# In the latent attention VectorE takes the low half of the transposed probabilities and the reciprocal one step late, behind the next step's maximum

## The diff under test

On VectorE the low half of `ptr` and the reciprocal move out of their places in the list of step n. A function `probs_low(n - 1)` does those of the step before, right behind the maximum of step n. Nothing else moves; the other engines' programs stay as they were.

```diff
+            def probs_low(n):
+
+                if 2 <= n < NB * G1 + 2:
+                    x = ("ptr", (n - 2) // NB, (n - 2) % NB)
+                    dst = ptw[(n - 2) % 4]
+                    low(dst[:, 1, :, :].rearrange("p k n -> p (k n)"), x, ptw_high, n - 1,
+                        dst[:, 0, :, :].rearrange("p k n -> p (k n)"))
+                if n < NB * G1:
+                    u = 16 * (n % 4)
+                    dve.wait_ge(*emptied(("sc", n // NB, n % NB)))
+                    dve.reciprocal(mxs[:, u + 4:u + 6], mxs[:, u + 2:u + 4]).then_inc(recip_made, 1)
+
             for n in range(STEPS):
                 u = 16 * (n % 4)
+                if n < NB * G1:
+                    x = ("sc", n // NB, n % NB)
+                    dve.wait_ge(*full(x))
+                    dve.tensor_reduce(mxs[:, u:u + 2], psum(x)[:, :].rearrange("p (i k) -> p i k", i=2),
+                                      AX_X, ALU.max, negate=True).then_inc(max_made, 1)
+                if n > 0:
+                    probs_low(n - 1)
                 for x in attention_step(n):
-                    if x[0] == "sc":
-                        dve.wait_ge(*full(x))
-                        dve.tensor_reduce(...).then_inc(max_made, 1)
-                    elif x[0] == "ptr":
-                        b = x[2]
-                        low(ptw[b % 4][:, 1, :, :].rearrange("p k n -> p (k n)"), x, ptw_high, n - 1,
-                            ptw[b % 4][:, 0, :, :].rearrange("p k n -> p (k n)"))
-                        if n < NB * G1:
-                            dve.wait_ge(*emptied(("sc", n // NB, n % NB)))
-                            dve.reciprocal(mxs[:, u + 4:u + 6], mxs[:, u + 2:u + 4]).then_inc(recip_made, 1)
-                    elif x[0] == "cc":
+                    if x[0] == "cc":
...
-                    else:
+                    elif x[0] not in ("sc", "ptr"):
                         fold_low1(x)
...
-                if n < 2:
-                    dve.wait_ge(*emptied(("sc", 0, n)))
-                    dve.reciprocal(mxs[:, u + 4:u + 6], mxs[:, u + 2:u + 4]).then_inc(recip_made, 1)
```

More of the change, by code:

```diff
@@ L1652, in lag_matrices @@
                                   over(lag2[:, s, c, :].bitcast(F32), P), ALU.mult).then_inc(lag_tiles, 1)
+            def probs_low(n):
[8 more added lines that the diff above has]
+                    dve.reciprocal(mxs[:, u + 4:u + 6], mxs[:, u + 2:u + 4]).then_inc(recip_made, 1)
             for n in range(STEPS):
                 u = 16 * (n % 4)
-                for x in attention_step(n):
-                    if x[0] == "sc":
-                        dve.wait_ge(*full(x))
-                        dve.tensor_reduce(mxs[:, u:u + 2], psum(x)[:, :].rearrange("p (i k) -> p i k", i=2),
-                                          AX_X, ALU.max, negate=True).then_inc(max_made, 1)
-                    elif x[0] == "ptr":
-                        b = x[2]
-                        low(ptw[b % 4][:, 1, :, :].rearrange("p k n -> p (k n)"), x, ptw_high, n - 1,
-                            ptw[b % 4][:, 0, :, :].rearrange("p k n -> p (k n)"))
-                        if n < NB * G1:
-                            dve.wait_ge(*emptied(("sc", n // NB, n % NB)))
-                            dve.reciprocal(mxs[:, u + 4:u + 6], mxs[:, u + 2:u + 4]).then_inc(recip_made, 1)
-                    elif x[0] == "cc":
+                if n < NB * G1:
[5 more added lines that the diff above has]
+                    probs_low(n - 1)
+                for x in attention_step(n):
+                    if x[0] == "cc":
                         g, t = x[1:]
```

## The program it belongs to

```python
x = x + _L0_xattn_ref(...); x = x + _L0_attn_ref(...); x = x + _L0_ffn_ref(...)
x = x + _L1_xattn_ref(_layernorm(x), ctx_512, Wq, w_kc_q, w_kc_kv, W_qr, W_kr, Wo)   # this one
x = x + _L1_attn_ref(...); x = x + _L1_ffn_ref(...)

def _L1_xattn_ref(hidden_q, kv_c, ...):      # b = 2, s = 256, l = 256, H = 16
    q_big = einsum('bshk,hkq->bshq', (hidden_q @ Wq.T).reshape(b, s, H, K), w_kc_q)
    q_r = einsum('bshq,hqr->bhsr', q_big, W_qr)
    k_r = einsum('bld,hdr->bhlr', kv_rope, W_kr)
    attn = softmax(einsum('bhsr,bhlr->bhsl', q_r, k_r))
    ctx_c = einsum('bhsl,bld->bhsd', attn, kv_rope)
    return einsum('bhsd,hkd->bshk', ctx_c, w_kc_kv).reshape(b, s, H * K) @ Wo.T
```

## Baseline

| what | value |
|---|---|
| time, median of 3 runs | 600.25 us (598.81 to 602.45) |
| the profiled execution's own time | 597.97 us |
| its span in the trace | 595.8 us |
| granted TensorE clock, mean | 0.983 |
| busy: TensorE matmul / VectorE / ScalarE / GpSimd | 542.0 (91%) / 354.5 (59%) / 270.0 (45%) / 156.9 (26%) us |
| first to last maximum of the latent attention (L1659) | 227.2 to 373.7 us |
| VectorE low half of the transposed probabilities (L1316, PTW) | x32, 690 ns each; 47.0 us idle before them, until ScalarE's high half (L1013) |
| GpSimd scaling (L1877) | x64, two a block, 482 ns each |

### Its profile

One profiled execution on the slowest core, in us unless ns is written; L12 is line 12 of the kernel. 1 busy time (PEld: TensorE's weight loads), 2 busy tenths in 40 slices (PEclk: granted clock), 3 DMA queues, 4 the chain that ended last, 5 costly groups with the idle time before them and its releaser, 6 DMA issues.

```text
span 595.8 us, 7531 instructions
## 1 busy us (share of the span) xinstructions
PE 542.0 (91%) x2802; PEld 430.5 (72%) x2802; DVE 354.5 (59%) x725; ACT 270.0 (45%) x500; POOL 156.9 (26%) x182
## 2 busy tenths in 40 slices
PE   6789999989999998999999898859498999989997
PEld 3556666767788867888888786749476777767775
DVE  5486379878889975654654665871736434444410
ACT  4855303178964346543544535223216545563300
POOL 5500200220754051221121133306020242784000
PEclk9999999999999999999999999968799999999999
DMA  9430133070060305104200203001003322110000
GB/s 348 171 141 2 52 161 141 1 281 3 0 274 2 151 0 191 49 1 150 89 2 1 88 1 110 25 0 50 0 1 156 150 102 98 48 50 1 1 36 36
DMA packets 7380, 47.08 MB, mean 79 GB/s; under 512 B 816, under 2 KB 1072, under 8 KB 4272
## 3 DMA queue, kind: packets, MB, share of 16 engines
q1 hardware_dynamic: 7344, 46.59, 20.7%
HBM read 45.54 MB, written 1.05 MB: 78 GB/s over the span
## 4 chain that ended last, share of the span: by engine, by line
PE 60%; DVE 21%; ACT 11%; issue 4%; POOL 3%; DMA 1%; SPq 0%; DVEq 0%; ACTq 0%
PE bank L460 12%; PE bank L462 11%; PE bank L461 11%; PE bank L542 4%; DVE STG L1756 2%; PE bank L970 2%; PE bank L968 2%; PE bank L969 2%; PE bank L471 2%; PE bank L786 2%; PE bank L710 1%; PE bank L689 1%; PE bank L749 1%; POOL STG L1845 1%; PE bank L532 1%
## 5 line engine op out<-in xcount | busy, mean ns | idle before, releaser
L1877 POOL TENSOR_SCALAR PW<-PW,CONST 128x256 f32<-128x256 f32 x64 | 30.0, 482 | 122.8 <-DVE CONST L1667 112.7
L1816 POOL TENSOR_TENSOR RING<-STG,RING 128x512 fp32r<-128x512 f32 (+1 forms) x33 | 39.5, 1227 | 77.3 <-ACT RING L1253 77.3
L1316 DVE TENSOR_TENSOR PTW<-bank,PTW 128x512 fp32r<-128x512 f32 x32 | 22.1, 690 | 47.0 <-ACT PTW L1013 47.0
L1756 DVE TENSOR_TENSOR STG<-STG,bank 128x512 f32<-128x512 f32 x33 | 22.5, 683 | 36.2 <-ACT STG L1281 36.0
L1226 ACT ACTIVATE PW<-bank,CONST 128x256 f32<-128x256 f32 x32 | 15.2, 475 | 56.1 <-DVE CONST L1659 56.0
L460 PE MATMUL bank<-XT,RING 128*128 128x512 f32 x88 | 35.3, 402 | 4.8 <-POOL RING L1816 2.9
L1845 POOL TENSOR_SCALAR STG<-STG,CONST 128x512 f32<-128x512 f32 x24 | 19.2, 819 | 76.3 <-DVE CONST L1486 76.3
L461 PE MATMUL bank<-XT,RING 128*128 128x512 f32 x88 | 34.3, 390 | 0.0
L462 PE MATMUL bank<-XT,RING 128*128 128x512 f32 x88 | 34.3, 390 | 0.0
L661 PE MATMUL bank<-FCT,XT 128*128 128x512 f32 x128 | 30.6, 393 | 1.9 <-DVE XT L1316 1.9
L460 PE MATMUL bank<-WO,CC 128*128 128x512 f32 x64 | 27.1, 423 | 4.8 <-DVE CC L1316 2.5
(11 more groups left out here) (305 smaller groups left out, 1563.6 us busy)
## 6 DMA issues: line engine op xcount, KB each, us to landing
STG<-in_queries SPq DMA_DIRECT2D x4, 2176.0 KB, 8.5
STG<-in_mlp SPq DMA_DIRECT2D x11, 704.0 KB, 4.1
STG<-in_values SPq DMA_DIRECT2D x4, 1280.0 KB, 6.8
STG<-in_fc SPq DMA_DIRECT2D x4, 1024.0 KB, 5.8
STG<-in_pj SPq DMA_DIRECT2D x4, 1024.0 KB, 5.0
STG<-in_fold_qk SPq DMA_DIRECT2D x1, 2048.0 KB, 11.7
STG<-in_fold_vo SPq DMA_DIRECT2D x1, 2048.0 KB, 7.6
WDF<-in_wd SPq DMA_DIRECT2D x2, 1024.0 KB, 6.9
```

The lines of the kernel that those rows point to most:

```text
L1316: dve.tensor_tensor(dst, psum(x)[:, :] if src is None else src, high.bitcast(F32), ALU.subtract).then_inc(*freed(x))
L1756: dve.tensor_tensor(hh[k % 2], sg[k % 2], bank[bank_of[x] + 1][:, :], ALU.mult).then_inc(*freed(x))
L1816: last = pool.tensor_tensor(dst[:, s], raw[:, s], high[:, s].bitcast(F32), ALU.subtract)
L1877: last = pool.tensor_scalar(pw[:, b % 4, i, :], pw[:, b % 4, i, :], mxs[:, u + 4 + i:u + 5 + i], 1.0, ALU.mult, ALU.mult)
```

## Timing with the edit

Slower: a run takes 1.7% more time than it did.

The changed kernel takes 611.27 us (median of 4, 609.73 to 611.71) against 600.71 for the kernel before, a ratio of 1.0172 with a 95% interval of 1.0135 to 1.0209. It is slower, by 7 to 11 us.

What follows compares the result with a forecast made beforehand. TensorE was taken to bound most of the stage, so VectorE's order could shorten only places where TensorE idles. The terms -3.5 + 1.5 + 1.0 + 1.0 summed to about 0, giving 600.0 us, 8 times in 10 between 595.8 and 604.0.

Steps and rivals of the forecast that it cites:

- about 3.5 us would come back between 360 and 380 us: Where VectorE's order sets the pace, about 3.8 us of TensorE's idle time stands; 3 to 4 us back, called 3.5.
- in step 13 a query tile would stall 1.5 us: Step 13: `qp` needs the bank of step 12's `ptr`, freed one maximum later; about 1.5 us lost where TensorE was full.
- steps 21 to 24 would lose 1 us net: Around steps 21 to 24 the same stall eats the saved wait, and step 23 has little cover; about 1 us net lost.
- the end would lose 1 us: At the end the last `ptr` low half falls behind the lag matrix of 1.22 us, about 1 us later.
- The early steps: Steps 2, 3 and 5, among the short steps where the reciprocal might hold up the transpose, 1 us each.
- the forecast's slower way to end (about 604 us): Reciprocal holds up the transpose in short steps 2, 3, 5, 23, 31, 1 us each; slower by over 0.5%: chance 0.23.
- The range: Whole kernel: 595.8 to 604.0 us, 8 times in 10; fast end about 595.5 from 1.6 + 3.8 us back, stalls hidden.

Runs made afterwards that it cites:

- the repeat: The changed kernel measured once more, unaltered, against the kernel before: 608.91 us (median of 4) against 601.50 (median of 16), ratio 1.0127.

## Afterwards

### Why the prediction was wrong

600.0 us was forecast, within 595.8 to 604.0, as a gain of 3.5 us and three losses of 1.5, 1.0 and 1.0; 611.27 was measured. The main cause is that the reciprocal and the low half of the probabilities, one step late, arrive after TensorE wants them. From the first transpose of the probabilities to the first transpose after the attention (below, "the attention") the changed kernel takes 174.6 us instead of 166.8, and a second pair of traces repeats both within 0.1 us. With only the low half late the attention takes 168.6 us (603.00 for the kernel), with only the reciprocal late 171.4 (605.03 for the kernel); the kernel before took 601.50 beside them and the fully changed one 608.91. Losses and gains by place are read from how far each block's transpose lags behind that of the kernel before.

- *That about 3.5 us would come back between 360 and 380 us, because VectorE no longer idles 1.56 us before the low half.* This term failed first: 1.12 us came back. TensorE's waits for VectorE there, 1.42 and 2.34 us in the kernel before, did shrink to 0.32 in all, but behind a new wait of 2.12 us for GpSimd's scaled probabilities, by which TensorE came later. With the reciprocal in its own step and only the low half late the same stretch still won no more than 1.17 us. VectorE hardly got faster, since its wait moved to the next instruction that needs ScalarE. In ScalarE's order the copy of the high half of the weight fold (`WO`) stands behind the two exponentials and the copy of the probabilities and ends at 380.46, so VectorE waits for it instead. In VectorE's timeline of the changed kernel the next maximum comes 3.34 us after the last:

```profile
377.76 0.68 DVE L1671 TENSOR_REDUCE CONST<-bank 128x2 f32<-128x512 f32 x1
378.36 0.68 DVE L1316 TENSOR_TENSOR PTW<-bank,PTW 128x512 fp32r<-128x512 f32 x1
378.96 0.15 DVE L1664 RECIPROCAL CONST<-CONST 128x2 f32<-128x2 f32 x1
380.49 0.69 DVE L1316 TENSOR_TENSOR WO<-bank,WO 128x512 fp32r<-128x512 f32 x1 [1.38 <-ACT WO L1013]
381.10 0.68 DVE L1671 TENSOR_REDUCE CONST<-bank 128x2 f32<-128x512 f32 x1
```

  In the kernel before it came after 3.52 us, with the same fold and no wait at it, because the low half's wait had covered ScalarE's copy:

```profile
366.08 0.68 DVE L1659 TENSOR_REDUCE CONST<-bank 128x2 f32<-128x512 f32 x1
368.33 0.69 DVE L1316 TENSOR_TENSOR PTW<-bank,PTW 128x512 fp32r<-128x512 f32 x1 [1.56 <-ACT PTW L1013]
368.94 0.16 DVE L1667 RECIPROCAL CONST<-CONST 128x2 f32<-128x2 f32 x1
369.01 0.67 DVE L1316 TENSOR_TENSOR WO<-bank,WO 128x512 fp32r<-128x512 f32 x1
369.60 0.68 DVE L1659 TENSOR_REDUCE CONST<-bank 128x2 f32<-128x512 f32 x1
```

  Over the three steps before the last maximum VectorE takes 13.17 us instead of 13.47.
- *That in step 13 a query tile would stall 1.5 us for the bank that the late low half of the step before frees.* The wait was 1.53 us, as reckoned. But the rule holds for every tile that lies eight places behind a late one, and step 14 added another 0.55: 2.32 us in all. With the low halves of steps 12 and 20 alone back in place the waits moved one step on, to 1.98 us each, and nothing was won (174.4 us for the attention).
- *That steps 21 to 24 would lose 1 us net.* They lost 3.39. The bank wait of 1.54 and the wait of 1.83 for the scaled probabilities replaced the 1.63 of before, as said, but behind the first the granted clock fell to 0.71 from 340 to 345 us. Block 20's transpose lost 2.68 us with that fall, and 1.69 with only the low half late, where the wait is the same and the clock 1.00. So the fall cost about 1.0 us, read from one trace of each (the second trace of the changed kernel lost 2.48, with the same fall).
- *That the end would lose 1 us, the last low half coming behind a lag matrix.* It lost 0.86, with a wait of 1.38 us of TensorE for that low half. It takes the late reciprocal too: with only the low half late that wait was 0.34 us, and from block 31's transpose to the last output's matmuls it took 6.8 us against 7.0 in the kernel before.
- *The early steps* had no term in the sum, only a place in the forecast's slower way to end (about 604 us). Blocks 0 to 5 lost 2.29 us: 1.72 us of wait for the reciprocal at block 2's transpose, then 0.55 and 0.38 for the low half.
- *The range* did not cover even the repeat's 608.91 us. Its ends were also loosely added: 1.6 + 3.8 us off 600.25 is 594.9, not 595.5, and five stalls of 1 us on 600.0 are 605, not 604. And it had no room for what happens outside the attention. In the profiled execution 4.34 us were lost before it, in untouched code, at a granted clock of 0.77 to 0.89 between 10 and 30 us. The unchanged kernel lost 1.70 there in its second trace. Over all eight traces taken the attention's first transpose starts between 230.3 and 235.4 us. Whether the order of work later in the kernel has any share in this is not shown. The stretch after the attention was 1.5 us longer in the first pair of traces and 1.6 in the second, without a cause shown. The repeat's 7.4 us between medians is near the attention's 7.8 alone.

The sign of every added term was right, but the wait was moved rather than removed. The gain was taken for three times its size, and the losses were counted at three places where there are at least six.

### What to carry to other kernels

Idle time in front of an instruction is won only if the next instruction on that engine does not wait for the same producer. Here VectorE's 47.0 us of waiting before the low half fell to 1.2 us and the time between two maxima only from 3.52 to 3.34 us, since the weight fold's copy stands behind the others in ScalarE's order. Before putting off an instruction that nobody seems to hurry for, list all that it releases (a bank, a count, an operand) and go through every step for the consumer with the least work in front of it; one such place found by hand is not the sum.

### What the runs showed of the hardware

A wait of about 1.5 us of TensorE can be followed by some microseconds at a lower granted clock, or not. Behind a wait of 1.54 us that ends at 340.57 the changed kernel has 0.71:

```profile
340.00:345.00 5.00, 4.43 (x18) 3.21 (x18) 2.98 (x6) 3.02 (x8) 0.94 (x2) 0.71 0.00 0
```

With only the low half late the same wait of 1.54 us ends at 337.30, and the clock stays at 1.00:

```profile
335.00:340.00 5.00, 3.46 (x22) 2.41 (x22) 3.17 (x6) 3.35 (x9) 0.93 (x2) 1.00 0.00 0
340.00:345.00 5.00, 4.44 (x31) 3.32 (x29) 3.71 (x8) 3.39 (x10) 0.93 (x2) 1.00 0.20 33
```

The same happens eight steps earlier: behind 1.53 us the changed kernel keeps 1.00, and with the reciprocals of steps 2, 22 and 28 put back it has 0.70 from 292 to 296 us. The clock has two levels, 1.2 and 2.4 GHz, and 0.71 is a mix of both; from 342.6 to 344.6 us it is 0.50, the lower one. The Trainium skill, "TensorE: Matmul & The Clock Gate", Part 1, says that a monitor sets the level by how busy the array has been; these traces agree in that the fall comes behind a wait, and show that the same wait does not always bring it.

VectorE's lag tile (128x1024, both inputs in SBUF) takes 1.19 to 1.22 us alone and 1.82 to 2.88 us when it begins while GpSimd builds its own two. In each of the eight traces it then ends 1.07 to 1.09 us after GpSimd's last, whenever it began. In the changed kernel, VectorE and then GpSimd:

```profile
391.02 2.87 DVE L1651 TENSOR_TENSOR LAGL<-CONST,LAG 128x1024 fp32r<-128x1024 f32 x1
```

```profile
389.05 3.76 POOL L1891 TENSOR_TENSOR LAGL<-CONST,LAG 128x1024 fp32r<-128x1024 f32 x2
```

GpSimd ends at 392.81 and VectorE at 393.89. With only the low half late GpSimd ended at 386.47 and VectorE, begun at 385.74, at 387.56, after 1.82 us. The Trainium skill, "SBUF — State Buffer", "Who interferes with whom", says that a VectorE instruction with two inputs in SBUF contends with a GpSimd instruction that reads SBUF, for a port that one of them holds alone for a whole instruction. The traces agree: the end is tied to GpSimd's end and not to VectorE's start, as if the tile ran after GpSimd's rather than beside it at a lower rate.
